# Distance attention: norms and gate tiles placed between the four outputs of a batch, and the gates of seven batches compared ahead of the eighth

**Profiler page.** The page is one execution under the profiler, slowest core; times in us unless marked ns, Lnnn a source line. Parts: engine busy times, 40 slices in busy tenths (PEclk is TensorE's granted clock), DMA queues, the critical chain, the costliest instruction groups (busy, mean ns, idle before and its releaser), DMA issues. The chain is left out here.

```text
span 1477.3 us, 32112 instructions
## 1 busy us (share of the span) xinstructions
PE 1376.4 (93%) x10628; PEld 1028.3 (70%) x10628; DVE 980.2 (66%) x1909; ACT 727.1 (49%) x1243; POOL 252.2 (17%) x497
## 2 busy tenths in 40 slices
PE   5968999999899999999978799999899999999998
PEld 4855656666577665665657688888778878778886
DVE  5756788888523788888859666766656555475555
ACT  2322677777522377777743155545423432344444
POOL 4100112222110112322224211101312121000000
PEclk9985999999999599999998799999999998899999
DMA  8995567877476467777732100000000000000000
GB/s 279 380 375 172 143 176 192 202 193 187 116 230 213 99 160 185 194 189 191 198 98 86 33 1 1 0 0 1 1 1 1 0 1 0 1 15 29 14 29 29
DMA packets 103723, 163.14 MB, mean 110 GB/s; under 512 B 11424, under 2 KB 54048, under 8 KB 102368
## 3 DMA queue, kind: packets, MB, share of 16 engines
q1 hardware_dynamic: 102752, 161.29, 38.8%
q0 software_dynamic: 896, 0.92, 0.3%
HBM read 94.01 MB, written 67.63 MB: 109 GB/s over the span
## 5 line engine op out<-in xcount | busy, mean ns | idle before, releaser
L870 DVE TENSOR_REDUCE block_max<-bank 128x4 f32<-128x512 f32 x640 | 408.1, 683 | 98.5 <-PE bank L927 97.5
L844 ACT ACTIVATE attn_probs<-bank 128x512 f32<-128x512 f32 x640 | 348.2, 597 | 193.5 <-PE bank L927 191.0
L1294 PE MATMUL bank<-xt_sb,expert_parts_sb 128*128 128x512 f32 (+1 forms) x1536 | 367.7, 399 | 3.9 <-POOL tail_ones L1425 2.3
L1294 PEld LDWEIGHTS bank<-xt_sb,expert_parts_sb 128*128 128x128 f32 x1536 | 288.3, 189 | 72.5 <-POOL tail_ones L1425 2.4
L934 PE MATMUL bank<-k,q 48*128 48x512 f32 (+3 forms) x1024 | 314.9, 404 | 25.1 <-PEq L277 14.5
L947 PE MATMUL bank<-q,k 49*128 49x512 f32 (+3 forms) x1024 | 302.2, 373 | 3.6 <-DMA q<-q_parts 1.7
L1304 ACT ACTIVATE spare<-bank,ffn_bias 128x512 f32<-128x512 f32 x256 | 176.2, 690 | 221.0 <-PE bank L1294 205.5
L1313 DVE SCALAR_TENSOR_TENSOR spare<-spare,ffn_share 128x512 f32<-128x512 f32 x224 | 166.9, 756 | 116.7 <-ACT spare L1304 116.2
L947 PEld LDWEIGHTS bank<-q,k 49*128 49x128 f32 x1024 | 166.0, 194 | 102.4 <-ACT attn_probs L844 88.7
L927 PE MATMUL bank<-later,pick 64*128 64x128 bf16 (+2 forms) x1280 | 204.6, 244 | 0.0
L934 PEld LDWEIGHTS bank<-k,q 48*128 48x128 f32 x1024 | 171.9, 199 | 44.7 <-DVE block_max L870 23.5
(11 more groups left out here) (135 smaller groups left out, 1456.2 us busy)
## 6 DMA issues: line engine op xcount, KB each, us to landing
k<-k_parts SPq DMA_DIRECT2D x128, 192.0 KB, 3.6
q<-q_parts SPq DMA_DIRECT2D x128, 192.0 KB, 3.8
attn_v<-v_ones SPq DMA_DIRECT2D x64, 256.0 KB, 4.0
weighed<-attn_raw SPq DMA_DIRECT2D x64, 256.0 KB, 2.0
q_parts<-qkv_out_parts SPq DMA_DIRECT2D x16, 512.0 KB, 5.4
k_parts<-qkv_out_parts SPq DMA_DIRECT2D x16, 512.0 KB, 4.8
v_ones<-qkv_v SPq DMA_DIRECT2D x8, 1024.0 KB, 6.2
spare<-weighed SPq DMA_DIRECT2D x32, 256.0 KB, 4.1
```

Source lines behind the costliest of these rows:

```text
L844: act.activation(probs[r % 2][:, u, :], exp_bank[exp_bank_of(r, u)][:, :], ACT.Exp, scale=SCALE).then_inc(s_exp_read, 1)
L870: dve.tensor_reduce(out, blocks, AX.X, ALU.max).then_inc(s_max_read, 1)
L1294: mm = pe.matmul(self.unit_bank[u % 4][:, :], self.sh.expert_parts[wi][:, k, e, m * P:(m + 1) * P], self.sh.xt[:, xi, k, bass.ds(S * b, S) ...
```

**Timings so far.**

- median of 3 runs: 1473.81 us (1472.07 to 1479.61)
- the profiled execution: 1478.88 us, span in the profile 1477.3 us
- PE, TensorE matmul busy: 1376.4 us, 93% of the span
- DVE, VectorE busy: 980.2 us, 66%
- ACT, ScalarE busy: 727.1 us, 49%
- POOL, GpSimd busy: 252.2 us, 17%
- mean granted TensorE clock: 0.94
- outputs of the distance attention (L1741) on PE: 73.7 us, from 1072.2 to 1280.6 us
- gate of both ffn layers (L1097) on PE: from 782.0 to 1293.0 us

**Reference program.**

```python
# distance attention, on layernorm(x)
q = x @ Wq + bq;  k = x @ Wk + bk;  v = x @ Wv + bv
q_sq = jnp.sum(q * q, axis=-1);  k_sq = jnp.sum(k * k, axis=-1)
dist_sq = q_sq[:, :, None] + k_sq[:, None, :] - 2.0 * (q @ k^T)
attn = jax.nn.softmax(jnp.exp(-dist_sq), axis=-1)
out = (attn @ v) @ Wo + bo
# ffn, on layernorm(x)
gate = x @ gate_w.T + gate_b
_, idx = jax.lax.top_k(gate, 2)                      # of 8 experts
counts = zeros(8).at[idx.reshape(-1)].add(1.0)       # over all 4096 tokens
expert_out = relu(x @ expert_w[e].T + expert_b[e])   # every expert, every token
out = sum over e of expert_out * counts[e] / idx.size
```

**Change tried.** The norms of batch b+1 move from the end of its projection to places after the first (keys) and second (queries) output of batch b, into the two banks of the transposes (`fold_bank`), so that transposes now wait for `s_q_norm`. The gate's four tiles follow the four outputs one by one. VectorE keeps the gate at the end of the step, after the layernorm's moments, where it did so after the first output. Before the outputs TensorE waits for the low parts of the next batch's projections and, as before, for the low parts of the transposed tokens. For the second ffn, VectorE compares the gates of seven batches and adds them up before the last gate is made, which TensorE now does after unit 7 of the experts, not 6; the comparisons of the last batch follow. The first ffn does what it did, through the same functions.

```diff
--- before.py
+++ after.py
@@ -1086,18 +1086,19 @@
         self.sh, self.bank = sh, bank
         self.s_made, self.s_kept, self.s_part = [sh.semaphore(f"{name}_{n}") for n in ("made", "kept", "part")]
 
-    def multiply(self, pe, b):
-
-        if not is_first(b):
+    def multiply(self, pe, b, tiles=range(TT)):
+
+        if not is_first(b) and 0 in tiles:
             pe.wait_ge(self.s_kept, b)
-        for j in range(TT):
+        for j in tiles:
             at = 2 * NE * j
             for xi, columns in ((0, 2 * NE), (1, NE)):
                 for k in range(KT):
                     mm = pe.matmul(self.bank[:, at:at + columns], self.sh.xt[:, xi, k, bass.ds(S * b + P * j, P)],
                                    self.sh.gate_parts[:, k, 0:columns], start=(xi == 0 and k == 0),
                                    stop=(xi == 1 and k == KT - 1), skip_group_check=True)
-        mm.then_inc(self.s_made, 1)
+        if TT - 1 in tiles:
+            mm.then_inc(self.s_made, 1)
 
     def keep(self, dve, b):
         dve.wait_ge(self.s_made, b + 1)
@@ -1260,18 +1261,24 @@
         diagonal = self.beats.rearrange("p t e j -> p t (e j)")[:, :, ::NE + 1]
         pool.memset(diagonal, 0.0).then_inc(self.s_clear, 1)
 
-    def choose(self, dve):
-
-        dve.wait_ge(self.s_clear, 1)
-        g = self.sh.gates
+    def compare(self, dve, e, tiles):
+
+        g, one = self.sh.gates[:, tiles, :], self.sh.gates[:, tiles, e:e + 1]
+        for lo, hi, op in ((0, e, ALU.is_ge), (e + 1, NE, ALU.is_gt)):
+            if lo < hi:
+                dve.tensor_tensor(self.beats[:, tiles, e, lo:hi], g[:, :, lo:hi],
+                                  one.broadcast_to([P, tiles.stop - tiles.start, hi - lo]), op).then_inc(self.s_beats, 1)
+
+    def compare_all(self, dve, tiles):
         for e in range(NE):
-            for lo, hi, op in ((0, e, ALU.is_ge), (e + 1, NE, ALU.is_gt)):
-                if lo < hi:
-                    dve.tensor_tensor(self.beats[:, :, e, lo:hi], g[:, :, lo:hi],
-                                      g[:, :, e:e + 1].broadcast_to([P, B * TT, hi - lo]), op).then_inc(self.s_beats, 1)
-        dve.wait_ge(self.s_beats, 2 * NE - 2)
-        dve.tensor_reduce(self.rank, self.beats, AX.X, ALU.add).then_inc(self.s_rank, 1)
-        dve.wait_ge(self.s_rank, 1)
+            self.compare(dve, e, tiles)
+
+    def add_beats(self, dve, tiles, nth):
+        dve.wait_ge(self.s_beats, (2 * NE - 2) * nth)
+        dve.tensor_reduce(self.rank[:, tiles, :], self.beats[:, tiles, :, :], AX.X, ALU.add).then_inc(self.s_rank, 1)
+
+    def choose(self, dve, parts):
+        dve.wait_ge(self.s_rank, parts)
         dve.tensor_scalar(self.chosen, self.rank, TOP_K - 0.5, None, ALU.is_lt).then_inc(self.s_chosen, 1)
         dve.wait_ge(self.s_chosen, 1)
         dve.tensor_reduce(self.won[:, :], self.chosen.rearrange("p t e -> p e t"), AX.X, ALU.add).then_inc(self.s_won, 1)
@@ -1401,6 +1408,7 @@
         ln = LayerNorm(nc, ctx, sh, "dist_ln", sh.psum[6:8], sh.xt_part(0), sh.xt_part(1), at.tokens)
         gate = Gate(sh, "dist_gate", score_bank[0])
         LAST = B - 1
+        ALL, EARLY, LATE = slice(0, TT * B), slice(0, TT * LAST), slice(TT * LAST, TT * B)
 
         with nc.Block() as block:
             @block.sync
@@ -1522,7 +1530,10 @@
             @block.vector
             def _(dve):
                 dve.wait_ge(s_ones, 1)
-                ffn1.choose(dve)
+                dve.wait_ge(ffn1.s_clear, 1)
+                ffn1.compare_all(dve, ALL)
+                ffn1.add_beats(dve, ALL, 1)
+                ffn1.choose(dve, 1)
                 ffn1.take_share(dve)
 
                 def step1(b, p, half, first, last):
@@ -1566,11 +1577,15 @@
                         dve.wait_ge(s_made, UN * b + 5 + i)
                         dve.tensor_copy(vw[p][:, 2 * i:2 * i + 2, 0:D],
                                         unit_bank[i][:, :].rearrange("p (t d) -> p t d", d=D)).then_inc(s_vw, 1)
+
+                def take_key_norm(b, p):
                     dve.wait_ge(s_made, UN * b + 7)
-                    dve.tensor_scalar(k_norm[p][:, :], unit_bank[2][:, 0:2 * TT:2], -1.0, None,
+                    dve.tensor_scalar(k_norm[p][:, :], fold_bank[0][:, 0:2 * TT:2], -1.0, None,
                                       ALU.mult).then_inc(s_k_norm, 1)
+
+                def take_query_norm(b):
                     dve.wait_ge(s_made, UN * b + 8)
-                    dve.tensor_copy(q_norm[:, :], unit_bank[3][:, :]).then_inc(s_q_norm, 1)
+                    dve.tensor_copy(q_norm[:, :], fold_bank[1][:, :]).then_inc(s_q_norm, 1)
 
                 dve.wait_ge(s_const, 32)
                 for k in range(KT):
@@ -1583,6 +1598,8 @@
                 for u in range(2, QK):
                     low(0, 0, u)
                 project(0, 0)
+                take_key_norm(0, 0)
+                take_query_norm(0)
                 ln1.take_lo(dve, LAST, 0)
 
                 def step(b, p, half, first, last):
@@ -1607,20 +1624,30 @@
                         dve.scalar_tensor_tensor(out=sh.x[:, TT * b + j, :], in0=out_bank[j % 2][:, 0:D],
                                                  scalar=recip[:, j:j + 1], in1=sh.x[:, TT * b + j, :],
                                                  op0=ALU.mult, op1=ALU.add).then_inc(s_added, 1)
-                        if j == 0 and not first:
-                            gate.keep(dve, b - 1)
+                        if j == 0 and not last:
+                            take_key_norm(b + 1, 1 - p)
+                        if j == 1 and not last:
+                            take_query_norm(b + 1)
                         if j > 0:
                             wait_apart(dve, s_added, TT * b + j)
                             ln.add_up(dve, b, j - 1)
                     wait_apart(dve, s_added, TT * b + TT)
                     ln.add_up(dve, b, TT - 1)
                     ln.take_moments(dve, b)
+                    if not first:
+                        gate.keep(dve, b - 1)
                 each_batch(dve, step, head=2)
                 ln.normalise(dve, LAST)
+                dve.wait_ge(ffn2.s_clear, 1)
+                dve.wait_ge(gate.s_kept, LAST)
+                ffn2.compare_all(dve, EARLY)
                 ln.take_lo(dve, LAST, 0)
+                ffn2.add_beats(dve, EARLY, 1)
                 gate.keep(dve, LAST)
                 dve.wait_ge(gate.s_kept, B)
-                ffn2.choose(dve)
+                ffn2.compare_all(dve, LATE)
+                ffn2.add_beats(dve, LATE, 2)
+                ffn2.choose(dve, 2)
                 ffn2.take_share(dve)
 
                 def step2(b, p, half, first, last):
@@ -1688,6 +1715,7 @@
                     if is_first(b):
                         fold()
                     elif not is_first(b - 1):
+                        pe.wait_ge(s_q_norm, b)
                         ln.turn(pe, b - 2)
                     for j in range(TT):
                         if j % 2 == 0:
@@ -1696,17 +1724,21 @@
                                         lambda i, k: sh.xt[:, i, k, bass.ds(S * b + j * P, P)], lambda i, k: wp[i][:, 2, k, :])
                         if j % 2:
                             mm.then_inc(s_made, 1)
-                    pe.wait_ge(s_lo, QK * (b + 1))
-
+
+                def norm_keys(b):
                     pe.wait_ge(s_summed, 2 * b + 2)
                     for t in range(TT):
-                        mm = pe.matmul(unit_bank[2][:, 2 * t:2 * t + 2], square[KT][:, t * P:(t + 1) * P],
+                        mm = pe.matmul(fold_bank[0][:, 2 * t:2 * t + 2], square[KT][:, t * P:(t + 1) * P],
                                        ones[:, 0:2], start=True, stop=True)
                     mm.then_inc(s_made, 1)
 
-                    pe.matmul(unit_bank[3][:, :], ones[:, :], square[0][:, :], start=True, stop=True).then_inc(s_made, 1)
+                def norm_queries(b):
+                    pe.matmul(fold_bank[1][:, :], ones[:, :], square[0][:, :], start=True, stop=True).then_inc(s_made, 1)
 
                 project(0, 0)
+                norm_keys(0)
+                norm_queries(0)
+                pe.wait_ge(s_q_norm, 1)
                 ln1.turn(pe, LAST)
 
                 def step(b, p, half, first, last):
@@ -1725,15 +1757,16 @@
                     if not last:
                         project(b + 1, 1 - p)
                     else:
+                        pe.wait_ge(s_q_norm, B)
                         ln.turn(pe, b - 1)
                     if not first:
                         pe.wait_ge(ln.s_lo, KT * b)
                         pe.wait_ge(s_exponent, TT * b + TT)
-                        gate.multiply(pe, b - 1)
                     pe.wait_ge(s_probs, TT * b + TT)
                     pe.wait_ge(s_ones, 3)
                     pe.wait_ge(s_vw, 2 * b + 2)
-                    pe.wait_ge(s_q_norm, b + 1 if last else b + 2)
+                    if not last:
+                        pe.wait_ge(s_lo, QK * (b + 2))
```

(8 more changed lines are left out.)

**Forecast.** TensorE was taken to bound the distance stage: 3.8 us gained less a 1.7 us new wait, net 2.1 us in six batches, 12.6 us, plus 1.3 us in the expert stage, about 14 us: 1459 us, range 1448 to 1477.

**Effect.** Run time went down by 0.86%.

The kernel after took 1464.55 us (median of 19 runs, 1459.57 to 1471.41), the kernel before beside it 1476.35 us (19 runs, 1471.48 to 1483.55). The ratio is 0.9914, interval 0.9898 to 0.9930: 12.7 us faster by the ratio (0.0086 of 1476.35); the two medians lie 11.8 us apart.

The account below looks back on a forecast made before the run.

Parts of the forecast that it names:

- The clock falls at the cluster of wait and narrow matmuls: Distance stage, TensorE: GpSimd wait, norm and gate matmuls drop the clock to 0.89; scattering them gains 3.3 us a batch.
- A new wait for the gate's bank, 1.7 us a batch: Before the next scores: TensorE waits 1.7 us until VectorE, after the moments, has kept the gate from their PSUM bank.
- Net 2.1 us in each of six batches, 12.6 us: Distance stage: 3.8 us off each batch, less the new 1.7 us wait, over six batches.
- The wait for GpSimd ahead of the norms, 0.9 us with 0.4 left: Of TensorE's 0.88 us wait, 0.4 us stays because the wait for the transposed tokens' low parts still precedes the outputs.
- The early comparison of seven batches, 1.3 us: Expert stage: comparing seven batches early takes perhaps 1.3 us off TensorE's 1.56 us wait.
- The batches outside the sum: Batches beyond the six summed; the last, where nothing is projected, was counted as unchanged.
- The strongest way to be slower: New wait beside a gate tile drops the clock over scores and projections: six times 1.2 us, about 1481 us; slower 0.13.

**Why the prediction was right, and where its terms were off.**

The change made the kernel 12.7 us faster (ratio 0.9914, interval 0.9898 to 0.9930). The main cause is TensorE's granted clock. In the distance attention the same 1064 matmuls took 203.4 us where they had taken 221.6, at a granted clock of 0.97 in place of 0.90, a gain of 18.2 us; idle time of TensorE rose by 6.3 us, mostly a new wait, and the stretch became 11.8 us shorter. The forecast gain was about 14 us. The mechanism was right; that the sum came so near has luck in it, as the terms below show.

**The clock falls at the cluster of wait and narrow matmuls: right, and shown.** Prediction: spread the norms and gate tiles between the outputs, and 3.3 us a batch come back. In two undisturbed batches the clock went from 0.89 to 1.00 and the busy time from 29.2 to 25.7 us, 3.5 us. Three observations show that it takes the cluster. The wait alone did not do it: with the change and the order of the two score banks turned, TensorE waited 0.86 to 1.54 us ahead of the outputs in six batches, and the stage was granted 0.98. The gate block alone did not: between expert units, with no wait, 24 matmul records took 5.84 us ahead of it and 5.85 us behind. Both together did: with the norms moved and the gate left as one block ahead of the outputs, TensorE waited 1.45 to 1.57 us ahead of that block in each of six batches, matmuls behind it ran slow in five of these, the stage was granted 0.90 as before, PE was busy for 221.4 us, and the ratio was 0.9987 (0.9963 to 1.0011). Waiting that was saved cannot be the gain, since TensorE's idle time rose. And with dense matmuls put among the gate's tiles in the kernel before, about 15 us of work, the clock rose to 0.95 and TensorE was busy for only 1.85 us more.

The Trainium skill's page "TensorE: Matmul & The Clock Gate", section "Part 1: The HAM clock gate", says that the clock has two levels and that activity releases the higher one; the traces agree: with the norms alone moved, eight output records took 3.79 us just after a wait and the gate block, and 2.0 us where the clock was up. How much waiting and narrow work together is enough was not settled.

**A new wait for the gate's bank, 1.7 us a batch: right.** The gate is kept, that is copied out of its PSUM bank, only after the moments, and the next scores use that bank. Six waits of 1.7 to 1.9 us, 11.1 us in all, stood before the scores. With the order of the two score banks turned they shrank to 1.8 us in all, with the kept gate as releaser.

**Net 2.1 us in each of six batches, 12.6 us: high in sum.** Batches 1 to 6 gave 9.5 us. Four of them gave 2.6 to 2.8 us each (30.2 to 30.4 us before, 27.5 to 27.6 after), more than forecast; batch 1 lost 0.9 us and batch 5 lost 0.4. These two had been the shorter ones before, with 28.5 and 28.7 us: there the fall of the clock had cost less (gate block and outputs took 11.2 us, 12.8 in the other four), and the prediction took one of the four dearer batches for all six. In batch 5 the clock also fell once more behind the new wait: two groups of four matmul records of its score tiles took 1.90 and 1.49 us where 1.08 us is a group's time at full clock, and the batch took 29.0 us where its neighbours took 27.6 and 27.5. That is the feared case, that the new wait beside a gate tile drops the clock over the scores; it happened once in the profiled execution.

**The wait for GpSimd ahead of the norms, 0.9 us with 0.4 left: sized well for the middle, not for the start, and not for the reason given.** In batches 2 to 6 nothing was left ahead of the outputs. Batch 1 waited 1.57 us there for the low parts of the transposed tokens. But the prediction counted this saving and the new wait for the gate's bank as two separate terms, and they hang together: where turning the banks took the new wait away, waits of 0.86 to 0.98 us for the low parts came back in batches 2 to 6. The late start of the scores had been hiding them.

**The early comparison of seven batches, 1.3 us: wrong, nothing.** From the first expert unit to the end the kernel took 196.7 us before and 196.6 after, and TensorE's wait in it was 1.56 us in both. The counts are ready at 1279.6, but the matmul that totals them stands behind twelve expert units in TensorE's order and runs at 1281.88; VectorE waited 2.59 us for it. Before, it ran 0.15 us after the counts were ready. The earlier comparison only turned work of VectorE into waiting. The step that failed is that shortening one link of a chain was counted without the next link's fixed place. That placing the total earlier would give the 1.56 us was not tried.

**The batches outside the sum: they moved too.** The last batch, counted as unchanged, took 23.3 us from its scores to the first expert unit before and 20.5 after. The wait of 3.51 us in it is the same and the clock falls there as before, but a gate block at half clock (3.57 us) no longer stands between that wait and the outputs. Batch 0 gained 1.4 us (23.9 to 22.5 us), 0.9 of it a wait for the copy of the query norms that stood ahead of its outputs. Against these stands a loss of 2.0 us at the start of the stage, from the first value projection to the first scores (6.7 to 8.7 us): the transposes there now wait 0.8 us for the copy of the query norms, and 1.0 us is the first value projection itself (4.36 to 5.35 us), with the same instructions; why it took longer was not settled.

So the forecast 13.9 us lost 3.1 in the six batches and 1.3 in the expert layer, won 2.8 and 1.4 in the last batch and batch 0, and lost 2.0 at the start: about 11.8 us, as in the profiled executions. Terms that nobody had counted, 2.2 us together, made up half of what the counted ones missed. That is luck.

**The strongest way to be slower**, that the clock falls in every batch all the same, did not come. But moving the gate alone came near it: the clock rose only to 0.94, falling behind four of the six new waits before the scores; 10.1 us of busy time came off, and waits ate it all, 11.1 us for the gate's bank and 6.8 us, where 0.9 stood before, for the copy of the query norms, less 4.7 us of waiting for GpSimd that went: ratio 1.0016 (0.9996 to 1.0036). The gain needs both parts: the gate's spreading for the clock, and the norms' moving because the gate block had been hiding that copy.

**What to carry to other kernels.**

When the engine that bounds a stage shows less than the full granted clock, look for what it did just before the fall: here about 1 us of waiting with 24 narrow matmuls in one piece cost 3.5 us a batch in that block and the work behind it, more than the wait itself. The narrow matmuls were cheaper here one by one between wide ones; but check what each block was hiding, and which buffer its new place keeps busy: with the gate alone moved the copy that its block had hidden cost 5.9 us more of waiting, and the bank held by the late gate 11.1 us. Turning the order of two banks took 9.3 of these away, and 4.5 came back as another wait, so that waits that follow one another do not add up as separate terms. A step taken out of a chain gave nothing here, because the next link has a fixed place in another engine's order. And before one batch is taken for all, read the others: two of six had much less to win.

**What was not expected of the hardware.**

The clock fell after idle times as short as 0.9 us when narrow matmuls followed, and it did not fall after each of the same pattern: of the batches with dense matmuls among the gate tiles, one ran its outputs in 9.30 us and another in 7.22, behind the same instructions and waits of 0.98 and 0.94 us. The Trainium skill's page "TensorE: Matmul & The Clock Gate", section "HAM oscillation — how this bites in real kernels", shows the clock falling at every long wait of a loop; here the waits were shorter and had narrow matmuls beside them.
